# A vision tower on one Trainium2 core: the second normalised h turned through DRAM and VectorE, with its FFN two tiles later

## The chip, the cores and the metric

The kernel runs on one core of a Trainium2 chip. The metric is the device time of one launch in microseconds (us); lower is better. A core has TensorE (PE; its weight loads are shown as PEld), VectorE (DVE), ScalarE (ACT), GpSimd (POOL) and SyncE (SP), each with its own instruction queue that runs in order, and 16 DMA engines. Engines wait for each other by semaphores.

## What is computed

64 images of 224x224 pixels with 3 channels are cut into 16x16 patches: 196 tokens an image, 256 channels. Cut to what matters:

```
h = patches @ W.T + b + position                       # 64 x 196 x 256
x = layernorm(h)
q, k = relu(x @ Wq.T) / 4, relu(x @ Wk.T) / 4          # 16 heads of 16 channels
out = rmsnorm(q @ (k.T @ v)) * silu(x @ Wu.T)
h = h + out @ Wo.T
x2 = layernorm(h)                                      # "the normalised second h"
acts = gelu(x2 @ input_patterns.T).mean over tokens    # 64 x 2048, "the FFN" below
h = h + (one row per image, from acts by three top-k stages)
```

All products run in pairs of rounded high and low parts (three products for each), so every operand that is turned is also split in two.

## The kernel before

Two parts run one after the other: `tower` (everything up to `acts`, about 1395 us) and `route` (the top-k stages and the last sum). The change touches `tower` alone.

The tower goes through 32 pairs of images (392 tokens). One round of its loop is one run of the list `ORDER` (line 252): each engine walks the same list of steps and issues what it has for a step, so the list sets every engine's queue. `kvu0` to `kvu5` and `q` are the projections, `kv` and `heads` the attention, `tok` and `turn_h` the next pair's embedding and its turning, `b` and `o` the splitting and turning of pixels of a later pair, `wo` the output projection with the residual sum, `norm` the second normalisation.

`f0` to `f15` are the 16 FFN tiles, 128 patterns each, six products of 392 columns on TensorE (line 545), then GELU with a sum over tokens on ScalarE (line 669). They belong to the pair of the round before and are spread over the round as filling between the steps of the attention, whose results need other engines. Four PSUM banks hold FFN tiles in turn.

x2 is made at `norm` by VectorE (line 847) in the layout tokens x channels, in the tile `work` (a part of `shared`). The FFN needs channels x tokens. At `turn_x`, just ahead of `f15`, TensorE turns it by eight transposes against an identity (`turn_tokens`, line 511) into two PSUM banks; ScalarE copies these out as the rounded high part (`high`, line 660), VectorE subtracts it to make the low part (`low`, line 824). `q` waits for this, since it uses the same banks, and `f0` of the next round.

GpSimd has only small things to do: 1/sqrt of the variances, `rstd_of_h2` at `wo` for x2 and `rstd_of_h` at `turn_h` for the next pair's first normalisation (lines 893 to 907). SyncE loads pixels (line 122) and stores the second h into DRAM (line 337) for `route`.

`FIRST` and `FINAL` are the lists for the first and the last pair. In `FIRST` the patterns' weights are turned into SBUF from `pat_nat`, a 2 MB tile that is not used after that.

Of the kernel before, what the change touches and what calls it, by code (L numbers as in the profile page):

```python
# [34 lines left out]
KEY_ROUNDS = 8  # L35
PAIR = 2


def passes(a_hi, a_lo, b_hi, b_lo):

    return ((a_hi, b_hi), (a_hi, b_lo), (a_lo, b_hi))


# [5 lines left out]
class Shapes:  # L49
    def __init__(self, x, tok_w, wq, patterns, process_w, process_v, output_w):  # L50
        self.images, self.chans, self.height, self.width = x.shape
        self.dim, patch_dim = tok_w.shape
        self.patch = 16
        assert patch_dim == self.chans * self.patch ** 2
        self.rows = self.height // self.patch
        self.cols = self.width // self.patch
        self.tokens = self.rows * self.cols
        self.tile = self.tokens // 2
        self.ptok = PAIR * self.tokens
# [10 lines left out]
        assert self.ptok <= 512 and self.tile <= P and self.halves == 2  # L70


# [51 lines left out]

def tower(nc, s, w, loaded_pixels, tok_w, tok_b, pos, mats, patterns, h2_dram):
    with ExitStack() as ctx:
# [48 lines left out]

        h2_stored = [sem(f"h2_stored{n}") for n in range(2)]

        tok_in, pat_in, bias_in, bias_made = sem("tok_in"), sem("pat_in"), sem("bias_in"), sem("bias_made")
# [17 lines left out]
        for d in range(s.halves):  # L196
            for g in range(s.in_tiles // 4):
                groups.append(("pat", [pat_nat[:, 4 * g + e, d * P:(d + 1) * P] for e in range(4)],
                               [t[:, d, 4 * g * P:4 * (g + 1) * P] for t in w.pat]))
# [35 lines left out]
        def flat(ap):  # L235
            return ap.rearrange("p t d -> p (t d)")

        HALF_P = P // 2

        def half_p(u):  # L240
# [10 lines left out]

        ORDER = [(step.rstrip("0123456789"), int("0" + step.lstrip("abcdefghijklmnopqrstuvwxyz_")))
                 for step in (
            "kvu0 kvu1 q f0 kvu2 o0 kvu3 f1 kvu4 o1 kvu5 f2 kv o2 f3 f4 heads tok f5 b0 f6 b1 f7 turn_g "
            "f8 b2 f9 wo b3 f10 norm turn_h f11 b4 f12 b5 f13 f14 turn_x f15 keep").split()]
        for kind, count in (("f", FFN), ("o", CHANS), ("b", s.ksubs)):
            assert [n for what, n in ORDER if what == kind] == list(range(count))
        FIRST = [(step.rstrip("0123456789"), int("0" + step.lstrip("abcdefghijklmnopqrstuvwxyz_OB")))
                 for step in (
            "O0 kvu0 O1 kvu1 O2 q B0 B1 f0 B2 kvu2 B3 B4 kvu3 B5 f1 kvu4 o0 kvu5 f2 kv o1 o2 f3 f4 heads tok f5 b0 f6 b1 "  # L260
            "f7 turn_g f8 b2 f9 wo b3 f10 norm turn_h f11 b4 f12 b5 f13 f14 turn_x f15 keep").split()]
        for kind, count in (("f", FFN), ("o", CHANS), ("b", s.ksubs), ("O", CHANS), ("B", s.ksubs)):
            assert [n for what, n in FIRST if what == kind] == list(range(count))
        FINAL = [(step.rstrip("0123456789"), int("0" + step.lstrip("abcdefghijklmnopqrstuvwxyz_"))) for step in (
            "kvu0 kvu1 q f0 kvu2 kvu3 f1 kvu4 kvu5 f2 kv f3 heads f4 f5 f6 f7 f8 turn_g f9 f10 f11 wo f12 norm f13 f14 "
            "f15 turn_x keep").split()]
        assert [n for what, n in FINAL if what == "f"] == list(range(FFN))
        LAST = s.pairs - 1

        def run_pair(steps, i, j, before=True, after=True, later=True):  # L270

            for what, n in FIRST if not before else FINAL if not (after or later) else ORDER:
                if what in ("O", "B"):
                    if what.lower() in steps:
                        steps[what.lower()](1, 1, n)
                    continue
                if what == "f" and not before and n % 2 == 0 and "pat" in steps:
                    steps["pat"](PAT_GROUPS[n // 2])
                if what not in steps:
                    continue  # L280
                if what in ("f", "keep"):
                    if before:
                        steps[what](2 * i + j - 1, (j + 1) % 2, n)
                elif what in "ob":
# [10 lines left out]
        def run_all(eng, steps):  # L295
            if "start" in steps:
                steps["start"]()
            run_pair(steps, 0, 0, before=False)
            run_pair(steps, 0, 1)
# [5 lines left out]
            for what, n in ORDER:  # L305
                if what in ("f", "keep") and what in steps:
                    steps[what](LAST, 1, n)

# [14 lines left out]
        def _(sp):  # L323
# [28 lines left out]
            for j in range(2):  # L352
                load(2 + j, j)
            with sp.Fori(0, s.quads - 2) as i:
                for j in range(2):
# [9 lines left out]
        def _(pe):  # L365
# [136 lines left out]

            def turn_tokens(p, made, turned, banks, free):

                pe.wait_ge(made, 2 * p + 2)
                for m in range(s.halves):
                    if free is not None:
                        pe.wait_ge(free, 2 * p + 3 + m)
                    for img in range(PAIR):
                        for t in range(2):  # L510
                            last = pe.transpose(gb[banks[m]][:, tok_cols(img, t)],
                                                work[:, img, t, m * P:(m + 1) * P], w.ident[0:T, 0:T])
                    last.then_inc(turned, 1)

            def turn_g(i, j, _):
                p = 2 * i + j

                is_last = isinstance(p, int) and p == s.pairs - 1
                turn_tokens(p, g_made, g_turned, TOK, None if is_last else h_t_made)

# [15 lines left out]
            def ffn(p, par, f):  # L536
# [17 lines left out]

                "turn_x": lambda i, j, _: turn_tokens(2 * i + j, x2_made, x2_turned, X2, None),
            })

        @block.scalar
        def _(act):
# [96 lines left out]
            def high(p, turned, used, per, banks, dst, made):  # L656
                since(act, used, per * p)
                for m in range(s.halves):
                    act.wait_ge(turned, 2 * p + m + 1)
                    act.activation(dst[:, m], gb[banks[m]][:, 0:T2], ACT.Copy).then_inc(made, 1)  # L660

            def gelu(p, par, f):
# [11 lines left out]
                "b": split_pixels, "tok": tok, "turn_h": copy_h, "q": q_relu, "kvu": k_and_v_or_tanh,  # L674
                "heads": squares, "f": gelu,
                "turn_g": lambda i, j, _: high(2 * i + j, g_turned, wo_done, 2, TOK, g_ts[0], g_high),
# [4 lines left out]
        def _(dve):  # L681
# [169 lines left out]
            def keep_sums(p, par, _):  # L851
# [7 lines left out]
                "o": turn_pixels, "b": split_pixels, "tok": tok, "turn_h": h_moments, "kvu": finish_gate, "kv": mask_kv,  # L859
                "heads": norm_and_gate, "wo": residual, "norm": normalise, "keep": keep_sums,  # L860
                "turn_g": lambda i, j, _: low(2 * i + j, g_high, TOK, g_ts, g_low),
                "turn_x": lambda i, j, _: low(2 * i + j, x2_high, X2, x2_ts, x2_low),
# [3 lines left out]
        def _(pool):  # L866
# [42 lines left out]
            def rstd_of_h2(i, j, _):  # L909
                p = 2 * i + j  # L910
                apart(pool, moments_made, 2 * p + 2, x2_made, 2 * p)
                power(p, 1, 5).then_inc(rstd2_made, 1)

            run_all(pool, {
                "start": lambda: rstd_of_h(0, 0), "turn_h": rstd_of_h, "wo": rstd_of_h2,
            })
# [606 lines left out]
```

## Time and profile before

| | |
|---|---|
| median of three runs | 1616.19 us (1615.31 to 1616.75) |
| span of the profiled execution, first to last instruction | 1612.5 us |
| TensorE busy | 1509.2 us |
| VectorE, ScalarE, GpSimd busy | 945.8, 929.7, 121.0 us |
| DMA | 99.50 MB |

The median lies 3.7 us above the span of the profiled execution; that is what lies around the span. A profile shows for each instruction when it ran, on which engine, with the line of the kernel, and what ended the idle time before it. TensorE's products are pipelined: each is shown for 0.34 us while the next starts 0.18 us after it, so what counts is the pitch from start to start. A share of busy time is an average over stages; what a change of one stage is worth is read in that stage.

### The profile page before, as it was taken

Reading aid. Unit: us, or ns where it says so; the run is one execution under the profiler, and the core shown is the slowest. Engines: PE = TensorE matmul, PEld = TensorE weight load, DVE = VectorE, ACT = ScalarE, POOL = GpSimd, SP = SyncE. Lnnn points to the kernel's source line nnn. Section 1 sums busy time; section 2 is a strip of 40 time slices with the busy share of each in tenths; the row PEclk is TensorE's granted clock in tenths of the full one; section 3 lists DMA queues with packets and bytes.
Section 4 is the critical chain, followed back from the end, with each engine's and each line's share of the span. In section 5 each row is a group of like instructions: output and inputs, shape, how many; then the busy total and the mean of one; then the engine's idle time right before and its main releaser. Section 6 shows DMA issues by size and latency. Waiting matters only on the chain. (4 is left out here: it accounts for less than half of the span.)

```text
span 1612.5 us, 34269 instructions
## 1 busy us (share of the span) xinstructions
PE 1509.2 (94%) x10968; PEld 1411.5 (88%) x10968; DVE 945.8 (59%) x2448; ACT 929.7 (58%) x3299; POOL 121.0 (8%) x246
## 2 busy tenths in 40 slices
PE   8899999999999999999999999999999999776781
PEld 7799999999999999999999999999999998763670
DVE  6755666555555555555556556556665544375676
ACT  5566666666666666666666666666666655670330
POOL 2000000000000000000000000000000000000000
PEclk9999999999999999999999999999999999997795
DMA  9311111111111111111111111111110000268007
GB/s 211 76 46 46 45 44 44 44 44 39 40 44 44 44 44 44 44 44 40 40 39 39 39 39 39 44 44 44 44 44 10 10 7 8 86 215 328 1 1 319
DMA packets 53246, 99.50 MB, mean 62 GB/s; under 512 B 16721, under 2 KB 35665, under 8 KB 52177
## 3 DMA queue, kind: packets, MB, share of 16 engines
q1 hardware_dynamic: 52272, 98.22, 20.6%
q10 hardware_dynamic: 928, 0.69, 0.2%
q8 instruction: 27, 0.44, 0.1%
q14 instruction: 19, 0.15, 0.0%
HBM read 73.17 MB, written 25.69 MB: 61 GB/s over the span
## 5 line engine op out<-in xcount | busy, mean ns | idle before, releaser
L669 ACT ACTIVATE ffn<-ffn 128x196 f32<-128x196 f32 x1024 | 329.4, 322 | 208.3 <-PE ffn L545 207.8
L545 PE MATMUL ffn<-x_t_hi,pat_w_hi 128*128 128x392 f32 x1024 | 361.4, 353 | 1.4 <-DVE x_t_lo L824 1.4
L545 PE MATMUL ffn<-x_t_lo,pat_w_hi 128*128 128x392 f32 x1024 | 348.4, 340 | 0.0
L545 PE MATMUL ffn<-x_t_hi,pat_w_lo 128*128 128x392 f32 x1024 | 348.4, 340 | 0.0
L760 DVE SCALAR_TENSOR_TENSOR shared<-shared,gen 98x512 f32<-98x512 f32 x64 | 44.0, 688 | 276.2 <-ACT shared L642 276.2
L545 PEld LDWEIGHTS ffn<-x_t_hi,pat_w_hi 128*128 128x128 f32 x1024 | 192.9, 188 | 5.7 <-DVE x_t_lo L824 1.6
L545 PEld LDWEIGHTS ffn<-x_t_lo,pat_w_hi 128*128 128x128 f32 x1024 | 194.2, 190 | 1.2
L669 ACT ACTIVATION_READ_ACCUMULATOR ffn<-ffn 128x1 f32 x1024 | 193.8, 189 | 0.0
L545 PEld LDWEIGHTS ffn<-x_t_hi,pat_w_lo 128*128 128x128 f32 x1024 | 192.8, 188 | 0.0
L473 PE MATMUL gen<-qkvu_w_hi,h_t_hi 128*98 128x512 f32 (+1 forms) x512 | 171.8, 336 | 0.2 <-issue 0.2
L473 PE MATMUL gen<-qkvu_w_lo,h_t_hi 128*98 128x512 f32 (+1 forms) x512 | 171.8, 336 | 0.0
L473 PE MATMUL gen<-qkvu_w_hi,h_t_lo 128*98 128x512 f32 (+1 forms) x512 | 171.8, 335 | 0.0
L728 DVE TENSOR_TENSOR patch_lo<-pixels,patch_hi 128x392 fp32r<-128x392 f32 x192 | 103.9, 556 | 57.8 <-ACT patch_hi L601 57.8
L424 PE MATMUL gen<-patch_hi,tok_w_hi 128*128 128x392 f32 x372 | 129.2, 347 | 0.0
L424 PE MATMUL gen<-patch_hi,tok_w_lo 128*128 128x392 f32 x372 | 127.2, 342 | 0.0
L424 PE MATMUL gen<-patch_lo,tok_w_hi 128*128 128x392 f32 x372 | 126.4, 340 | 0.0
L608 ACT ACTIVATE h_t_hi<-gen,bias 128x392 fp32r<-128x392 f32 x64 | 37.7, 588 | 140.4 <-PE gen L424 140.4
L893 POOL TENSOR_SCALAR rstd<-moments 98x4 f32<-98x4 f32 x64 | 21.6, 338 | 1212.3 <-DVE moments L740 1133.9
L722 DVE STREAM_TRANSPOSE pixels<-raw 128x448 f32<-128x448 f32 x192 | 108.4, 615 | 0.9
L601 ACT ACTIVATE patch_hi<-pixels 128x392 fp32r<-128x392 f32 x192 | 99.6, 522 | 5.4 <-DVE pixels L722 5.4
L473 PEld LDWEIGHTS gen<-qkvu_w_hi,h_t_lo 128*98 128x98 f32 x512 | 83.3, 163 | 16.8
L473 PEld LDWEIGHTS gen<-qkvu_w_lo,h_t_hi 128*98 128x98 f32 x512 | 83.3, 163 | 14.4
(215 smaller groups left out, 2809.9 us busy)
## 6 DMA issues: line engine op xcount, KB each, us to landing
raw<-in_x_dram SPq DMA_DIRECT2D x752, 56.0 KB, 2.0
h_dram<-h SPq DMA_DIRECT2D x128, 98.0 KB
process_nat<-ocess_input_weights_dram SPq DMA_DIRECT2D x8, 1024.0 KB, 4.9
process_t<-h_dram SPq DMA_DIRECT2D x8, 896.0 KB, 10.5
out_dram<-process_t SPq DMA_DIRECT2D x8, 896.0 KB, 6.2
h_early<-h_dram SPq DMA_DIRECT2D x4, 896.0 KB, 12.3
out_dram<-h_early SPq DMA_DIRECT2D x3, 896.0 KB, 4.5
pat_nat<-_ffn_input_patterns_dram SPq DMA_DIRECT2D x1, 2048.0 KB, 10.1
```

Of the source, the lines that this page charges most:

```text
L424: last = pe.matmul(gb[TOK[m]][:, 0:T2], a[:, ks, m * P:(m + 1) * P], b[:, ks], start=n == 0, stop=n == 3 * s.ksubs - 1)
L473: last = pe.matmul(into, a[:, d, tok_cols(img, t)], b[:, d, cols], start=n == 0, stop=n == 3 * s.halves - 1)
L545: last = pe.matmul(fb[f % FFN_BANKS][:, 0:T2], a[:, d, f * P:(f + 1) * P], b[:, d, :], start=n == 0, stop=n == 3 * s.halves - 1)
L601: act.activation(patch_part(patch[0], ks), turned_pixels(ks), ACT.Copy).then_inc(patch_high, 1)
L608: act.activation(h_ts[0][:, m], gb[TOK[m]][:, 0:T2], ACT.Identity, bias=w.bias[:, m:m + 1])
L669: last = act.activation(cols, cols, ACT.Gelu, accum_out=gelu_sum[:, par, at:at + 1])
L722: last = dve.transpose(pixels[:, 2 * c + h], raw[:, slot, h].rearrange("p i w j -> p w i j"))
L728: dve.tensor_tensor(patch_part(patch[1], ks), turned_pixels(ks), view(patch_part(patch[0], ks)), ALU.subtract).then_inc(patch_low, 1)
L760: dve.scalar_tensor_tensor(flat(gate[:, img]), flat(gate[:, img]), 1.0, gb[(0, 3)[img]][0:T, :], ALU.add, ALU.mult).then_inc(gate_made, 1)
L893: pool.tensor_scalar(rstd[:, which], moments[:, which, :, 1], LN_EPS, None, ALU.add).then_inc(pool_step, 1)
```

## The change

x2 is no longer turned by TensorE, but for the last pair. A new step `norm_out`, last in a round, has GpSimd store `work` into a scratch tensor in DRAM (`x2_dram`), wait until that has landed, and load it back in four DMAs into the freed `pat_nat`, as blocks of 28 tokens on 28 of 32 partitions and 64 channels in a row. In the next round, step `xt`, VectorE turns it in 32x32 blocks, even channels into one half and odd ones into the other (the pattern weights are turned with the same split of channels). At `xs` ScalarE makes the high part and VectorE the low part, both now out of SBUF. The FFN of a pair starts two tiles later: its first tile takes the place of the third, and its last two (`F14`, `F15`) run in the round after, behind `q` and `kvu3`. The first round has no FFN tile and the second two fewer; the last round has two more.

```diff
@@ turning in blocks, in the place of pat_nat
+        TURN_WORDS = s.blocks * s.halves * BLOCK
+        turning = pat_nat[:].rearrange("p t d -> p (t d)")
+        x2_runs = turning[:, 0:TURN_WORDS].rearrange("p (t f) -> p t f", t=s.blocks)
+        x2_t = turning[:, TURN_WORDS:2 * TURN_WORDS].rearrange("p (h t j) -> p h t j", h=s.halves, t=s.blocks)
@@ the list of steps
-            "kvu0 kvu1 q f0 kvu2 o0 kvu3 f1 kvu4 o1 kvu5 f2 kv o2 f3 f4 heads tok f5 b0 f6 b1 f7 turn_g "
-            "f8 b2 f9 wo b3 f10 norm turn_h f11 b4 f12 b5 f13 f14 turn_x f15 keep").split()]
+            "kvu0 kvu1 q xt F14 kvu2 o0 kvu3 xs F15 kvu4 o1 kvu5 f0 kv o2 keep f1 f2 heads tok f3 b0 f4 b1 f5 turn_g "
+            "f6 b2 f7 wo b3 f8 norm turn_h f9 b4 f10 b5 f11 f12 f13 norm_out")
...
-            "kvu0 kvu1 q f0 kvu2 kvu3 f1 kvu4 kvu5 f2 kv f3 heads f4 f5 f6 f7 f8 turn_g f9 f10 f11 wo f12 norm f13 f14 "
-            "f15 turn_x keep").split()]
+            "kvu0 kvu1 q xt F14 kvu2 kvu3 xs F15 kvu4 kvu5 f0 kv f1 keep heads f2 f3 f4 f5 f6 f7 turn_g f8 f9 f10 wo "
+            "f11 f12 norm f13 f14 f15 turn_x keep_last")
@@ q on TensorE
-                    since(pe, x2_low, 2 * p - 1 + m)
@@ squares on ScalarE, which write over work
-                since(act, x2_turned, 2 * p)
+                since(act, x2_stored, 16 * p)
@@ ScalarE, at xs
+            def high_of_x2(p):
+                act.wait_ge(x2_turned, 2 * p + 2)
+                since(act, ffn_done, FFN * p)
+                for m in range(s.halves):
+                    act.activation(by_run(x2_ts[0][:, m]), x2_t[:, m, :, 0:s.run], ACT.Copy).then_inc(x2_high, 1)
@@ VectorE, at xt and xs
+            def turn_x2(p):
+                dve.wait_ge(x2_in, 16 * GROUPS * (p + 1))
+                since(dve, x2_high, 2 * p)
+                since(dve, x2_low, 2 * p)
+                for m in range(s.halves):
+                    dve.transpose(x2_t[:, m], x2_runs[:, :, m::2]).then_inc(x2_turned, 1)
+
+            def low_of_x2(p):
+                for m in range(s.halves):
+                    dve.wait_ge(x2_high, 2 * p + m + 1)
+                    dve.tensor_tensor(by_run(x2_ts[1][:, m]), x2_t[:, m, :, 0:s.run], view(by_run(x2_ts[0][:, m])),
+                                      ALU.subtract).then_inc(x2_low, 1)
@@ GpSimd, at norm_out
+                apart(pool, x2_made, 2 * p + 2)
...
+                pool.dma_start(x2_dram[j].rearrange("(i t p) d -> p i t d", i=PAIR, t=2), work).then_inc(x2_stored, 16)
+                apart(pool, x2_stored, 16 * (p + 1))
+                runs = x2_dram[j].rearrange("(t r) (g f) -> g r t f", r=s.run, g=GROUPS)
+                for g in range(GROUPS):
+                    pool.dma_start(x2_runs[g * BLOCK:g * BLOCK + s.run], runs[g]).then_inc(x2_in, 16)
```

How the queues change is seen at two places. The first is GpSimd's queue from the second normalisation of a pair to that of the next, before (here for the pair behind the loop, in the same order as in it): `rstd_of_h2`, `rstd_of_h`, and `rstd_of_h2` of the next pair.

```order
L893 TENSOR_SCALAR rstd<-moments 98x4 [waits x2_made,moments_made]
L896 TENSOR_TENSOR rstd<-rstd,minus_half 98x4 [waits pool_step]
L893 TENSOR_SCALAR rstd<-moments 98x4 [waits squares_made,moments_made]
L896 TENSOR_TENSOR rstd<-rstd,minus_half 98x4 [waits pool_step]
L904 TENSOR_SCALAR rstd_half<-rstd 98x4 [waits pool_step]
L905 TENSOR_TENSOR rstd_sq<-rstd 98x4
L907 TENSOR_SCALAR rstd_sq_half<-rstd_sq 98x4 [waits pool_step]
```

And the same place after the change.

```order
L957 TENSOR_SCALAR rstd<-moments 98x4 [waits x2_made,moments_made]
L960 TENSOR_TENSOR rstd<-rstd,minus_half 98x4 [waits pool_step]
L957 TENSOR_SCALAR rstd<-moments 98x4 [waits squares_made,moments_made]
L960 TENSOR_TENSOR rstd<-rstd,minus_half 98x4 [waits pool_step]
L968 TENSOR_SCALAR rstd_half<-rstd 98x4 [waits pool_step]
L969 TENSOR_TENSOR rstd_sq<-rstd 98x4
L971 TENSOR_SCALAR rstd_sq_half<-rstd_sq 98x4 [waits pool_step]
L985 DMA x_dram<-shared 98x4x256 [waits x2_made]
L989 DMA pat_nat<-x_dram 28x14x64 [waits x2_stored]
L989 DMA pat_nat<-x_dram 28x14x64 x3
```

The store and the four loads stand behind the five instructions of `rstd_of_h`, though x2 itself was made before these.

The second place is VectorE's queue from the end of one round into the next, before: the low parts of x2 close the round, and the gate of `kvu2` and the pixel transposes open the next.

```order
L824 TENSOR_TENSOR x2_t_lo<-gen0,x2_t_hi 128x392 [waits x2_high]
L824 TENSOR_TENSOR x2_t_lo<-gen1,x2_t_hi 128x392 [waits x2_high]
L852 REGISTER_ALU
L854 ISA [waits gelu_done]
L854 COPY acts<-gelu_sum 128x16x2
L760 SCALAR_TENSOR_TENSOR shared<-shared,gen0 98x512 [waits tanh_made]
L722 STREAM_TRANSPOSE pixels<-raw 128x448 [waits raw_in3,patch_low,patch_high]
L722 STREAM_TRANSPOSE pixels<-raw 128x448
```

And after the change (`pat_nat` is now the tile of blocks).

```order
L882 STREAM_TRANSPOSE pat_nat<-pat_nat 128x448 [waits x2_low,x2_high,x2_in]
L882 STREAM_TRANSPOSE pat_nat<-pat_nat 128x448
L810 SCALAR_TENSOR_TENSOR shared<-shared,gen0 98x512 [waits tanh_made]
L772 STREAM_TRANSPOSE pixels<-raw 128x448 [waits raw_in3,patch_low,patch_high]
L772 STREAM_TRANSPOSE pixels<-raw 128x448
L887 TENSOR_TENSOR x2_t_lo<-pat_nat,x2_t_hi 128x392 [waits x2_high] x2
```

The new transposes, which wait for the loads, stand ahead of the gate and the pixels, and the low parts behind both.

## Rows read from the trace of the kernel before

**Rows 1.** The page, busy us (share of the span) and instructions.

```profile
PE 1509.2 (94%) x10968; PEld 1411.5 (88%) x10968; DVE 945.8 (59%) x2448; ACT 929.7 (58%) x3299; POOL 121.0 (8%) x246
```

**Rows 2.** Windows: length, busy us of PE, PEld, DVE, ACT, POOL, granted clock, DMA share, GB/s.

```profile
400.00:800.00 400.00, 400.00 (x2729) 379.45 (x2729) 230.94 (x597) 251.06 (x937) 35.58 (x70) 1.00 0.16 42
```

**Rows 3.** Timeline of TensorE over one beat: start us, duration, instruction.

```profile
404.63 0.35 PE L545 MATMUL ffn<-x_t_hi,pat_w_lo 128*128 128x392 f32 x1
404.82 0.84 PE L511 MATMUL gen<-ident,shared 98*128 98x98 f32 x8
...
405.70 0.34 PE L545 MATMUL ffn<-x_t_lo,pat_w_hi 128*128 128x392 f32 x1
...
419.21 0.34 PE L545 MATMUL ffn<-x_t_hi,pat_w_hi 128*128 128x392 f32 x1
...
446.95 0.84 PE L511 MATMUL gen<-ident,shared 98*128 98x98 f32 x8
```

**Rows 4.** Timeline of GpSimd in the same beat, rstd_of_h.

```profile
405.99 0.34 POOL L893 TENSOR_SCALAR rstd<-moments 98x4 f32<-98x4 f32 x1 [3.47 <-DVE moments L740]
406.42 1.20 POOL L896 TENSOR_TENSOR rstd<-rstd,minus_half 98x4 f32<-98x4 f32 x1
...
408.42 0.22 POOL L907 TENSOR_SCALAR rstd_sq_half<-rstd_sq 98x4 f32<-98x4 f32 x1 [0.20 <-POOL rstd_sq L905]
```

**Rows 5.** Timeline of VectorE in the same beat.

```profile
402.56 1.38 DVE L847 TENSOR_SCALAR shared<-h,moments,rstd 98x256 f32<-98x256 f32 x4 [1.24 <-POOL rstd L896]
...
407.31 1.04 DVE L824 TENSOR_TENSOR x_t_lo<-gen,x_t_hi 128x392 fp32r<-128x392 f32 x2 [0.59 <-ACT x_t_hi L660]
408.50 0.19 DVE L854 COPY acts<-gelu_sum 128x32 f32 x1 [0.15 <-ACT ffn L669]
415.03 0.69 DVE L760 SCALAR_TENSOR_TENSOR shared<-shared,gen 98x512 f32<-98x512 f32 x1 [6.34 <-ACT shared L642]
...
422.52 1.17 DVE L722 STREAM_TRANSPOSE pixels<-raw 128x448 f32<-128x448 f32 x2
```

**Rows 6.** Timeline of ScalarE in the same beat.

```profile
406.78 0.89 ACT L660 ACTIVATE x_t_hi<-gen 128x392 fp32r<-128x392 f32 x2 [1.00 <-PE ffn L545]
```

**Rows 7.** SyncE's DMA issues by line: ns min/median/max, first and last start us.

```profile
L337 SPq DMA_DIRECT2D h_dram<-h x128: 808/812/985, 63.4 to 1370.5; - x128
...
L122 SPq DMA_DIRECT2D raw<-in_x_dram x752: 315/316/2281, 6.5 to 1187.5; - x188
```

**Rows 8.** Timeline of SyncE at the start, the issue of pat_nat.

```profile
24.71 0.43 SPq L351 DMA_DIRECT2D pat_nat<-_ffn_input_patterns_dram  x1
```

**Rows 9.** Waits of SyncE: us in total, times, longest; the tower's last.

```profile
SPq L362 <- DMA h_dram<-h: 2.4, 1, 2.4
```

**Rows 10.** The page, DMA issues: KB each, median us from issue to landing.

```profile
raw<-in_x_dram SPq DMA_DIRECT2D x752, 56.0 KB, 2.0
```

**Rows 11.** DMA packets, MB, share: 1371 to 1372 (h2); 1393.8 to 1394.6 (216 B rows).

```profile
q1 hardware_dynamic: 118, 0.11, 38.5%
...
q1 hardware_dynamic: 145, 0.04, 38.3%
```

**Rows 12.** Timeline of TensorE, startup and last pair; the bracket is the wait before.

```profile
67.67 0.89 PE L511 MATMUL gen<-ident,shared 98*128 98x98 f32 x8 [2.88 <-DVE shared L847]
...
1358.55 0.89 PE L511 MATMUL gen<-ident,shared 98*128 98x98 f32 x8 [1.71 <-DVE shared L816]
...
1359.70 0.53 PE L545 MATMUL ffn<-x_t_hi,pat_w_lo 128*128 128x392 f32 x1
...
1362.97 0.37 PE L545 MATMUL ffn<-x_t_hi,pat_w_hi 128*128 128x392 f32 x1
```

**Rows 13.** Windows, columns as in rows 2.

```profile
66.00:70.00 4.00, 2.33 (x15) 1.88 (x16) 3.62 (x14) 1.32 (x3) 0.55 (x2) 1.00 0.26 75
...
1360.00:1361.00 1.00, 1.00 (x4) 1.00 (x4) 0.77 (x2) 0.09 (x1) 0.00 (x0) 0.50 0.06 16
...
1395.00:1400.00 5.00, 1.34 (x26) 1.38 (x27) 4.30 (x9) 3.09 (x10) 0.38 (x1) 0.71 0.97 392
```

More of the change, by code:

```diff
@@ L58, in __init__ @@
         self.tile = self.tokens // 2
+        self.run = 28
+        self.blocks = PAIR * self.tokens // self.run
         self.ptok = PAIR * self.tokens
@@ L70, in __init__ @@
         assert self.ptok <= 512 and self.tile <= P and self.halves == 2
+        assert self.run <= BLOCK and self.run * self.blocks == self.ptok and self.dim == 2 * P
 class Weights:
@@ L197, in tower @@
             for g in range(s.in_tiles // 4):
-                groups.append(("pat", [pat_nat[:, 4 * g + e, d * P:(d + 1) * P] for e in range(4)],
+                groups.append(("pat", [half_columns(pat_nat[:, 4 * g + e], d) for e in range(4)],
                                [t[:, d, 4 * g * P:4 * (g + 1) * P] for t in w.pat]))
@@ L258, in tower @@
[L258 to L263, printed above, removed]
@@ L264, in tower, with order @@
-        FINAL = [(step.rstrip("0123456789"), int("0" + step.lstrip("abcdefghijklmnopqrstuvwxyz_"))) for step in (
-            "kvu0 kvu1 q f0 kvu2 kvu3 f1 kvu4 kvu5 f2 kv f3 heads f4 f5 f6 f7 f8 turn_g f9 f10 f11 wo f12 norm f13 f14 "
-            "f15 turn_x keep").split()]
-        assert [n for what, n in FINAL if what == "f"] == list(range(FFN))
+        def order(text):
+            return [(step.rstrip("0123456789"), int("0" + step.lstrip("abcdefghijklmnopqrstuvwxyz_OBF")))
+                    for step in text.split()]
@@ new lines, in tower @@
+        LATE = 2
+        ORDER = order(
+            "kvu0 kvu1 q xt F14 kvu2 o0 kvu3 xs F15 kvu4 o1 kvu5 f0 kv o2 keep f1 f2 heads tok f3 b0 f4 b1 f5 turn_g "
+            "f6 b2 f7 wo b3 f8 norm turn_h f9 b4 f10 b5 f11 f12 f13 norm_out")
+        FIRST = order(
+            "O0 kvu0 O1 kvu1 O2 q B0 B1 p0 B2 kvu2 B3 B4 kvu3 B5 p1 kvu4 o0 kvu5 p2 kv o1 o2 p3 heads tok p4 b0 b1 "
+            "p5 turn_g b2 wo b3 p6 norm turn_h p7 b4 b5 norm_out")
+        FINAL = order(
+            "kvu0 kvu1 q xt F14 kvu2 kvu3 xs F15 kvu4 kvu5 f0 kv f1 keep heads f2 f3 f4 f5 f6 f7 turn_g f8 f9 f10 wo "
+            "f11 f12 norm f13 f14 f15 turn_x keep_last")
@@ L268, in tower, with run_pair @@
+        for steps, kinds in ((ORDER, (("f", FFN - LATE), ("o", CHANS), ("b", s.ksubs))), (FINAL, (("f", FFN),)),
+                             (FIRST, (("o", CHANS), ("b", s.ksubs), ("O", CHANS), ("B", s.ksubs), ("p", 8)))):
+            for kind, count in kinds:
+                assert [n for what, n in steps if what == kind] == list(range(count))
+        assert [n for what, n in ORDER if what == "F"] == list(range(FFN - LATE, FFN))
         LAST = s.pairs - 1
-        def run_pair(steps, i, j, before=True, after=True, later=True):
+        def run_pair(steps, i, j, before=2, after=True, later=True):
@@ L276, in run_pair @@
                     continue
-                if what == "f" and not before and n % 2 == 0 and "pat" in steps:
-                    steps["pat"](PAT_GROUPS[n // 2])
+                if what == "p":
+                    if "pat" in steps:
+                        steps["pat"](PAT_GROUPS[n])
+                    continue
+                if what == "F":
+                    if before == 2 and "f" in steps:
+                        steps["f"](2 * i + j - 2, j, n)
+                    continue
+                if what == "keep_last":
+                    if "keep" in steps:
+                        steps["keep"](2 * i + j - 1, (j + 1) % 2, n)
+                    continue
                 if what not in steps:
                     continue
-                if what in ("f", "keep"):
-                    if before:
-                        steps[what](2 * i + j - 1, (j + 1) % 2, n)
+                if what == "keep":
+                    if before == 2:
+                        steps[what](2 * i + j - 2, j, n)
+                elif what == "f":
+                    steps[what](2 * i + j - 1, (j + 1) % 2, n)
+                elif what in ("xt", "xs"):
+                    steps[what](2 * i + j - 1)
                 elif what in "ob":
@@ L297, in run_all @@
                 steps["start"]()
[L298 to L299 removed]
+            run_pair(steps, 0, 0, before=0)
+            run_pair(steps, 0, 1, before=1)
             with eng.Fori(1, s.quads - 1) as i:
@@ L304, in run_all @@
                 run_pair(steps, s.quads - 1, j, after=j == 0, later=False)
-            for what, n in ORDER:
-                if what in ("f", "keep") and what in steps:
-                    steps[what](LAST, 1, n)
+            if "f" in steps:
+                for n in range(FFN):
+                    steps["f"](LAST, 1, n)
+            if "keep" in steps:
+                steps["keep"](LAST, 1, 0)
         def since(eng, semaphore, value):
@@ L353, in _ @@
                 load(2 + j, j)
-            with sp.Fori(0, s.quads - 2) as i:
+            for j in range(2):
+                load(j + 4, j)
+                store(0, j)
+            with sp.Fori(1, s.quads - 2) as i:
                 for j in range(2):
@@ L501, in heads, with turn_tokens @@
                     last.then_inc(heads_done, 1)
-            def turn_tokens(p, made, turned, banks, free):
+            def turn_tokens(p, made, turned, banks, free, columns):
                 pe.wait_ge(made, 2 * p + 2)
@@ L518, in turn_g @@
                 is_last = isinstance(p, int) and p == s.pairs - 1
-                turn_tokens(p, g_made, g_turned, TOK, None if is_last else h_t_made)
+                turn_tokens(p, g_made, g_turned, TOK, None if is_last else h_t_made, whole_columns)
             def wo(i, j, _):
@@ L553, in _ @@
                 "heads": heads, "wo": wo, "f": ffn, "turn_g": turn_g,
-                "turn_x": lambda i, j, _: turn_tokens(2 * i + j, x2_made, x2_turned, X2, None),
+                "turn_x": lambda i, j, _: turn_tokens(2 * i + j, x2_made, x2_turned, X2, None, half_columns),
             })
```

31 lines of the change are left out of this document (22 added, 9 removed).

## The prediction, made before the changed kernel ran

> **What bounds the kernel now.** I read the page's busy shares first: TensorE is busy for 94% of the span [rows 1]. The windows by stage say where it is not: in the stretch 400 to 800 us it is busy for 400.00 of 400 us at a full granted clock, while VectorE and ScalarE are busy for 230.94 and 251.06 us [rows 2]. So the tower's loop is bound by TensorE alone. The timeline of TensorE then gives the beat: the transposes of the normalised second h start at 404.82 and again at 446.95, so a pair takes 42.13 us, with no gap [rows 3]. In such a loop a removed TensorE instruction is worth its place in the stream, and any wait of TensorE costs its whole length. The other engines matter only by how late they deliver; for that I read the timelines of GpSimd, VectorE and ScalarE in the same beat [rows 4 to 6].
>
> **What is removed.** Per pair, eight 98x98 transposes on TensorE. The last product before them starts at 404.63, the second one after them at 405.70; without them the second would start two pitches of 0.18 later, at 404.99 [rows 3]. They cost 0.70 us of stream. 31 of the 32 pairs lose them; for 30 this lies in the gapless loop: 30 x 0.70 = 21 us. Pair 0's stand in the startup behind 2.88 us in which TensorE waits for the normalised tile [rows 12]; up to 3.5 us more can go there. At the end, the last pair's round takes two FFN tiles more and can fill TensorE's wait of 1.71 us before turn_g [rows 12], while pair 1's round has two fewer. I take 4 us for both ends. Gain: 25 us.
>
> The order around it stays: between normalise and the end of a round stand three FFN tiles as before (f11 f12 f13 for f13 f14 f15), and F14, F15, f0 take the places of f0, f1, f2. keep moves behind o2, a copy of 0.19 us [rows 5] that no one waits for. The old reading of PSUM by ScalarE and VectorE becomes a reading of SBUF of the same shape; I cost that at nothing, since both engines have over a third of the beat free.
>
> **What is added, and its deadline.** Per pair: one store of 392 rows of 1 KB, a wait for it, four loads of 392 runs of 256 B each, two VectorE transposes. None is on TensorE, but f0 waits for their result. f0 stands where f2 stood, at 419.21 [rows 3], now 0.70 earlier: 418.5. The chain begins later than one would think. normalise ends at 403.94 [rows 5], but on GpSimd the store stands behind rstd_of_h of the next pair, whose last instruction ends at 408.42 + 0.22 = 408.6 [rows 4]. The store can't be issued before.
>
> At the far end, say the last load lands at T. VectorE then turns two halves (two block transposes of the same 128x448 shape take 1.17 us). Then, in its queue, come the gate of kvu2 (0.69) and the two pixel transposes of o0 (1.17), and only then the two subtractions that make the low part (1.04) [rows 5]; ScalarE's two copies (0.89 [rows 6]) run beside the gate and o0. Sum: T + 4.1 us until f0 may start. When the loads are late, everything behind xt in VectorE's queue is late with them (gate, o0, the mask), and ScalarE stands at xs with F15's gelu and kvu4's and kvu5's copies behind it; TensorE itself runs on until f0. Then it has f0 ahead of kv, six pitches or 1.1 us, on top of VectorE's 1.04 us of subtractions, in which ScalarE makes up the gelu and kvu4's copies; I cost the rest at nothing, and at 1 us a pair at most if that cover is too thin.
>
> So TensorE doesn't wait if T is at most 418.5 - 4.1 = 414.4, that is if the way through DRAM, D, takes at most 5.8 us from 408.6. Beyond that, the stall per pair is S = D - 5.8, on the path in full, 31 times.
>
> **The price of the way through DRAM.** No GpSimd DMA is in the trace. Its nearest kin on SyncE: the last store of h2, 98 rows of 1 KB, was issued in 0.81 us and landed 2.4 us after that, 3.2 in all [rows 7, 9]; a pixel load of 16 rows was issued in 0.32 us and landed at 2.0, so 1.7 after its issue [rows 7, 10]. A packet of a 1 KB store takes 0.385 x 16 us / 118 = 52 ns of a DMA engine, one of the load of 216 B rows 0.383 x 16 x 0.8 us / 145 = 34 ns [rows 11].
> - Lower bound, the issue hidden: the store has 392/16 = 24.5 packets on an engine instead of 6, so 3.2 + 18.4 x 0.052 = 4.2 us; the loads, 1568/16 = 98 packets on an engine, 2.0 + 98 x 0.034 = 5.3 us. D = 9.5, S = 3.7.
> - Upper bound, issue growing with rows: from 16 to 98 rows SyncE's issue grows by 0.49 us, 6 ns a row, so 2.6 us for 392 rows. Store 2.6 + 2.4 = 5.0; four loads one after the other 10.4 + 1.7 = 12.1. D = 17.1, S = 11.3.
> - Between them: pat_nat, 2048 rows, was issued in 0.43 us [rows 8], so rows alone don't cost SyncE; but GpSimd is the slower issuer by the rows, its power of a 98x4 tile takes 1.20 us [rows 4]. I take 1.5 us per DMA, the middle: the store stays at 4.2, the loads take 6.0 + 1.7 = 7.7. D = 11.9, S = 6.1 us.
>
> The Trainium skill speaks against the issuer too: "DMA: Bandwidth & Descriptors", section Specifications, has about 1 us to the first byte for GpSimd's queue and about 0.6 for SyncE's. By that each of the two hops would be 0.4 us longer, some 25 us in all, an estimate from that page; no row here shows it, and the sum doesn't use it.
>
> **The clock.** After its wait of 1.71 us at 1356.8, TensorE was granted 0.50, its lower level of 1.2 GHz [rows 12, 13]: ten products from 1359.70 to 1362.97 took 0.327 us each instead of 0.178, 1.5 us lost. After the wait of 2.88 us that ended at 67.67 the clock stayed at 1.00 [rows 12, 13]. So a fall is not certain; I count it for each stall, 1.5 us, since a stall of 6 us is longer than either of these waits.
>
> **Sum.** 31 x (6.1 + 1.5) - 25 = 211 us. The span of 1612.5 becomes 1823; the median lies 3.7 us above the span, 1616.2 + 211 = 1827 us.
>
> **Rivals.**
> 1. Hidden after all, faster. If a DMA costs only its landing and its bytes, D = 2 x 2.0 + 2 x 401 KB at 392 GB/s, the rate of one stretch of large loads [rows 13], is 6.0 us; S = 0.2 and the time 1616 + 6 - 25 = 1597. It decides at S = 25/31 = 0.8, D = 6.6. For it: a round leaves 14.6 us between normalise and f0, and nothing else moves data between 408 and 417. Against it: small packets at 34 and 52 ns, and GpSimd's queue order that gives 4.7 of the 14.6 us away. Chance 0.08. The Trainium skill has this as a rule in "DMA: Bandwidth & Descriptors", Anatomy of one DMA: 2.0 us plus bytes over 436 GB/s per GpSimd DMA; by it D = 5.8, and the estimate is 1591; no GpSimd DMA in this trace tests it.
> 2. Late, but the clock holds: 31 x 6.1 - 25 = 164, 1780 us; with the lower bound of D as well 31 x 3.7 - 25 = 90, 1706. Inside my range; part of the forecast's 0.80.
> 3. The issue on GpSimd is the bound: at 12 ns a row, twice SyncE's growth, four loads are issued in 19.6 us, D = 28.6, S = 22.8, 1616 + 31 x 24.3 - 25 = 2344 us. For it: five tiny instructions of GpSimd, from 405.99 to 408.6, take 2.6 us [rows 4]. Against it: nothing in the trace shows an issue that grows with rows beyond 6 ns. Chance of anything above the range 0.07.
> 4. Late by little, D between 6.6 and 9: 1620 to 1700, 0.03. Within 0.2% (3 us, about what a measurement of this kernel can tell from no change): 0.02. That the change doesn't do what it says, turn_x left in the loop or f0 still at its old place: the order rules both out.
>
> **How the numbers follow.** Forecast 0.80 with its own bounds: low 1706 from the lower D at full clock, high 31 x (11.3 + 1.5) - 25 = 372, 1988, from the upper D. The range 1700 to 1990 holds just that; the faster case (0.08), the same (0.02), a little late (0.03) and above (0.07) are left out, 0.20 together. Faster 0.08, same 0.02, slower 0.90.
>
> **What would show it.** In the new trace: TensorE waits at the FFN line for the low part of x2, about 6 us and 31 times, and a beat near 49.5 us; VectorE waits for a DMA before its new block transposes; GpSimd's store is issued about 4.7 us after normalise; windows behind the stall show a clock of 0.5. I am wrong if TensorE stays gapless (then D was under 5.8), if the wait sits at another line, or if the clock stays at 1.00 after waits of 6 us. Then the step that failed is D, the deadline, or the clock, in that order of likelihood.

## The result, and the profile after

The changed kernel takes 1780.03 us (median of four runs, 1776.7 to 1782.23), the kernel before 1616.47 on the same chip: a ratio of 1.1008, interval 1.0994 to 1.1023. It is 163.6 us slower; 1827 was predicted, inside a range of 1700 to 1990. Its profiled execution spans 1777.1 us.

The page's busy shares, which answer to [rows 1]:

```profile
PE 1556.4 (88%) x10720; PEld 1448.0 (81%) x10720; DVE 969.6 (55%) x2510; ACT 917.2 (52%) x3299; POOL 230.0 (13%) x401
```

TensorE has 248 instructions fewer, the eight transposes of 31 pairs, and yet more busy time than before: products that run at the lower clock are shown longer. The windows of the same stretch as in [rows 2] (length, busy us of PE, PEld, DVE, ACT, POOL, granted clock, DMA share, GB/s) show the loop:

```profile
400.00:800.00 400.00, 365.31 (x2354) 343.83 (x2351) 212.90 (x550) 220.66 (x836) 63.55 (x108) 0.96 0.19 55
```

TensorE was busy for 400.00 of these 400 us before and is now for 365.31. The waits of the whole span (us in total, times, longest) name who is late. These are the waits along the chain from the store to TensorE:

```profile
DVE pat_nat L882 <- DMA pat_nat<-x_dram: 367.3, 31, 12.6
...
ACT x_t_hi L710 <- DVE pat_nat L882: 130.3, 31, 5.0
PE ffn L589 <- DVE x_t_lo L887: 115.8, 31, 4.5
POOL pat_nat L989 <- DMA x_dram<-shared: 104.2, 29, 3.9
```

VectorE's 367.3 us and ScalarE's 130.3 cost nothing by themselves; the 115.8 us of TensorE do. They are 3.74 us a pair, 31 times, at the FFN line, for the low part of x2, as the prediction's last part asked. One beat shows the way. GpSimd's timeline, which answers to [rows 4] (start us, duration, line, instruction, the wait before it):

```profile
408.27 0.22 POOL L971 TENSOR_SCALAR rstd_sq_half<-rstd_sq 98x4 f32<-98x4 f32 x1 [0.20 <-POOL rstd_sq L969]
409.69 0.86 POOL L985 DMA_DIRECT2D x_dram<-shared  x1 [1.20 <-issue]
414.07 2.65 POOL L989 DMA_DIRECT2D pat_nat<-x_dram  x4 [3.52 <-DMA x_dram<-shared]
```

VectorE's in the same beat, which answers to [rows 5]:

```profile
402.42 1.38 DVE L910 TENSOR_SCALAR shared<-h,moments,rstd 98x256 f32<-98x256 f32 x4 [1.25 <-POOL rstd L960]
...
419.14 1.17 DVE L882 STREAM_TRANSPOSE pat_nat<-pat_nat 128x448 f32<-128x448 f32 x2 [12.57 <-DMA pat_nat<-x_dram]
420.24 0.65 DVE L810 SCALAR_TENSOR_TENSOR shared<-shared,gen 98x512 f32<-98x512 f32 x1
420.81 1.15 DVE L772 STREAM_TRANSPOSE pixels<-raw 128x448 f32<-128x448 f32 x2
421.89 1.00 DVE L887 TENSOR_TENSOR x_t_lo<-pat_nat,x_t_hi 128x392 fp32r<-128x392 f32 x2
```

And TensorE's, which answers to [rows 3]:

```profile
423.02 0.69 PE L589 MATMUL ffn<-x_t_hi,pat_w_hi 128*128 128x392 f32 x1 [4.51 <-DVE x_t_lo L887]
```

x2 is ready at 403.8. The store waits until 409.69, the loads until 414.07, VectorE until 419.14, f0 until 423.02; TensorE would have been there at 423.02 - 4.51 = 418.51. So the way through DRAM takes 419.14 - 408.49 = 10.65 us from the end of rstd_of_h in this pair, or 9.45 from the store's own start; between the two lies a gap of 1.2 us in which nothing that the profile shows holds GpSimd up. That gap is not typical: over the 31 stores it is 13.2 us in sum, 0.4 on average, 0.35 to 0.54 in 29 pairs and 1.20 in two. From its start to VectorE the way has a median of 9.48 us, so D, as the prediction counts it, is about 9.9. Over the pairs the stall lies between 2.3 and 4.5 us.

The DMA issues by line (ns min/median/max) and the page's time from issue to landing (KB each, median us) price the parts:

```profile
L985 POOL DMA_DIRECT2D x_dram<-shared x31: 855/855/996, 74.1 to 1497.9; - x31
L989 POOL DMA_DIRECT2D pat_nat<-x_dram x124: 666/666/688, 78.4 to 1504.5; - x124
x_dram<-shared POOLq DMA_DIRECT2D x31, 392.0 KB, 3.8
pat_nat<-x_dram POOLq DMA_DIRECT2D x124, 98.0 KB, 2.9
```

The clock falls behind the stall. Windows of 1 us in the same beat, columns as above:

```profile
416.00:418.00 2.00, 2.00 (x14) 1.70 (x13) 0.00 (x0) 0.00 (x0) 0.72 (x2) 1.00 0.57 142
423.00:424.00 1.00, 0.98 (x3) 0.98 (x4) 1.00 (x3) 0.41 (x2) 0.00 (x0) 0.50 0.37 93
...
426.00:427.00 1.00, 1.00 (x24) 1.00 (x20) 0.00 (x0) 0.14 (x2) 0.00 (x0) 0.50 0.41 122
427.00:428.00 1.00, 1.00 (x9) 0.88 (x6) 0.61 (x2) 0.00 (x0) 0.00 (x0) 0.66 0.23 79
428.00:429.00 1.00, 1.00 (x8) 1.00 (x7) 0.97 (x3) 0.23 (x1) 0.00 (x0) 1.00 0.46 122
```

TensorE ran at 1.00, waited 4.51 us, and then had 0.50, its 1.2 GHz, until about 427.7, 4.7 us behind the start of f0. Read in the same way behind each of the 31 stalls, the clock was low behind 28 and stayed at 1.00 behind three (of 3.38, 3.36 and 2.39 us).

What a fall costs can be read from the starts of f0 in successive rounds:

```profile
470.13 0.44 PE L589 MATMUL ffn<-x_t_hi,pat_w_hi 128*128 128x392 f32 x1 [3.38 <-DVE x_t_lo L887]
...
515.88 0.44 PE L589 MATMUL ffn<-x_t_hi,pat_w_hi 128*128 128x392 f32 x1 [4.05 <-DVE x_t_lo L887]
```

From 423.02 to 470.13 it is 47.11 us; less the wait of 3.38, TensorE took 43.73 for a pair. From 470.13, behind which the clock held, to 515.88 it is 45.75, less 4.05: 41.70. So that fall cost 2.0 us. Over the loop, 25 rounds with a fall take 43.89 on average, the two without one 41.70. In a kernel with no gap (the first below) the same products start 41.52 and 41.43 us apart by turns, 41.47 on average, so a wait costs about 0.2 us above its own length even where the clock holds.

### The profile page after: what moved, and what is told of

It is laid out like the page before. It is cut to its first block and busy times, and to the rows that moved or that the text cites. A ratio compares the mean times of both kernels' runs of the same rounds, so it can differ in the third digit from the quotient of the medians.

```text
span 1777.1 us, 34026 instructions
## 1 busy us (share of the span) xinstructions
PE 1556.4 (88%) x10720; PEld 1448.0 (81%) x10720; DVE 969.6 (55%) x2510; ACT 917.2 (52%) x3299; POOL 230.0 (13%) x401
## 5 line engine op out<-in xcount | busy, mean ns | idle before, releaser
L589 PE MATMUL ffn<-x_t_hi,pat_w_hi 128*128 128x392 f32 x1024 | 380.4, 371 | 117.2 <-DVE x_t_lo L887 115.8
L589 PE MATMUL ffn<-x_t_lo,pat_w_hi 128*128 128x392 f32 x1024 | 361.9, 353 | 0.0
L589 PE MATMUL ffn<-x_t_hi,pat_w_lo 128*128 128x392 f32 x1024 | 361.0, 353 | 0.0
L589 PEld LDWEIGHTS ffn<-x_t_hi,pat_w_hi 128*128 128x128 f32 x1024 | 204.0, 199 | 129.7 <-ACT ffn L719 58.7
L882 DVE STREAM_TRANSPOSE pat_nat<-pat_nat 128x448 f32<-128x448 f32 x62 | 36.3, 624 | 367.3 <-DMA pat_nat<-x_dram 367.3
L589 PEld LDWEIGHTS ffn<-x_t_lo,pat_w_hi 128*128 128x128 f32 x1024 | 206.2, 201 | 1.2
L589 PEld LDWEIGHTS ffn<-x_t_hi,pat_w_lo 128*128 128x128 f32 x1024 | 203.2, 198 | 0.0
L517 PEld LDWEIGHTS gen<-qkvu_w_hi,h_t_hi 128*98 128x98 f32 x512 | 84.3, 165 | 18.7 <-ACT q_t L668 5.3
```

What stands on the lines that cost most here:

```text
L517: last = pe.matmul(into, a[:, d, tok_cols(img, t)], b[:, d, cols], start=n == 0, stop=n == 3 * s.halves - 1)
L589: last = pe.matmul(fb[f % FFN_BANKS][:, 0:T2], a[:, d, f * P:(f + 1) * P], b[:, d, :], start=n == 0, stop=n == 3 * s.halves - 1)
L882: dve.transpose(x2_t[:, m], x2_runs[:, :, m::2]).then_inc(x2_turned, 1)
```

## The experiments

The theory behind the prediction: TensorE waits because the way through DRAM starts late (behind rstd_of_h) and is long, and each wait lowers its clock. The rivals: the new work of VectorE and ScalarE costs something too; it is not the order but the issuer, GpSimd, that is slow; what stands behind xt in VectorE's queue is the cause.

**Is it the DRAM way at all, and what are the transposes worth?** e1_no_dram: GpSimd's store, its wait and its loads go, and with them ScalarE's wait, ahead of its squares, for the store's landing; VectorE turns what lies in the blocks.

```diff
@@ GpSimd, at norm_out
-                if isinstance(p, int) and p == LAST:
-                    return
+                return
@@ VectorE, at xt
-                dve.wait_ge(x2_in, 16 * GROUPS * (p + 1))
```

> Leaves out the store, its wait and the four loads: VectorE turns whatever lies in the tile of blocks, so the FFN works on wrong numbers; all else stays. Theory A (the extra time is TensorE's wait for x2 on its way through DRAM, about 3.7 us a pair, and the low clock behind it): the wait at f0 is gone, the beat is 41.4 us, the time about 1590 us (31 x 0.70 and some 3 us at the ends below 1616). Rival B (the new work on VectorE and ScalarE, two block transposes and copies out of SBUF, delays the low part by itself): a wait at f0 of more than 1 us stays, the time is over 1630 us.

Measured: 1594.13 us (1593.1 to 1595.81) against 1615.19 before, ratio 0.9863 (0.9847 to 0.988). The window of 400 to 800:

```profile
400.00:800.00 400.00, 400.00 (x2704) 379.70 (x2703) 245.93 (x627) 250.66 (x942) 34.23 (x68) 1.00 0.16 44
```

TensorE has no gap. All of the loss is the DRAM way, and VectorE's and ScalarE's new instructions cost nothing. The beat is 41.47 us against 42.13 before [rows 3], so the transposes were worth 0.66 us a pair, 30 x 0.66 = 20 of the 21 us gained. What is left for the ends, 1 us, lies within the interval. One of the waits of this kernel shows why the 4 us forecast for the ends did not come:

```profile
PE gen L517 <- ACT q_t L668: 4.9, 1, 4.9
```

This wait is at 76.5 us, in the second pair, for a copy of ScalarE that was no wait of the kernel before. It takes the place of the 2.88 us of [rows 12] and of 0.89 more behind it. By the lists, the FFN tiles that moved two places later had stood there and covered it; no run puts one back.

**Is it the order in GpSimd's queue?** e2_early_store: the store is issued as soon as normalise is done, ahead of rstd_of_h; wait and loads stay.

```diff
@@ GpSimd: turn_x in two
+            def store_x(i, j, _):
+                apart(pool, x2_made, 2 * p + 2)
+                pool.dma_start(x2_dram[j]..., work).then_inc(x2_stored, 16)
...
-                "turn_h": rstd_of_h, "wo": rstd_of_h2, "norm_out": turn_x,
+                "turn_h": rstd_of_h, "wo": rstd_of_h2, "norm": store_x, "norm_out": turn_x,
```

> GpSimd issues the store at norm, ahead of rstd_of_h, and the loads where they were. Theory A with GpSimd's queue order as its cause: the store starts some 4 us earlier and lands (3.8 us) while rstd_of_h runs, the loads are issued from about 408.7 instead of 412 to 414 in the old beat and land 4.9 us later, 0.8 us ahead of what f0 needs: no wait, 1590 to 1600 us. Rival C (the two hops through DRAM are too long wherever they start): with the loads still behind rstd_of_h and the landing of the store, the wait at f0 shrinks by less than 2 us, and the time stays above 1690 us.

Measured: 1598.17 us (1593.01 to 1601.28), ratio 0.9877 (0.9856 to 0.9898): faster than both kernels, and 17 us below the one before. GpSimd's timeline, and VectorE's:

```profile
403.45 0.85 POOL L983 DMA_DIRECT2D x_dram<-shared  x1 [2.06 <-DVE shared L910]
...
407.95 2.76 POOL L994 DMA_DIRECT2D pat_nat<-x_dram  x4 [0.41 <-issue]
```

```profile
412.92 1.17 DVE L882 STREAM_TRANSPOSE pat_nat<-pat_nat 128x448 f32<-128x448 f32 x2 [7.31 <-DMA pat_nat<-x_dram]
...
415.67 1.00 DVE L887 TENSOR_TENSOR x_t_lo<-pat_nat,x_t_hi 128x392 fp32r<-128x392 f32 x2
```

From the store's start to VectorE it is 9.47 us, as long as in the changed kernel (9.45). Only the start is earlier, by some 6 us of the beat. The low part ends at 416.67 and TensorE begins f0 at 417.36 without a wait: 0.7 us of margin. So the way is as long as predicted at its lower bound, and it is hidden once five small instructions no longer stand ahead of it, but barely. TensorE's waits for x2 in the loop are not quite gone:

```profile
PE ffn L589 <- DVE x_t_lo L887: 0.7, 2, 0.4
```

**What is the clock's share?** e3_fill: TensorE runs 18 products of 392 columns into f0's own bank ahead of its wait for x2, so that it is not idle. The wait for that bank's GELU moves ahead of them.

```diff
@@ TensorE, ahead of f0
+                        for _ in range(18):
+                            pe.matmul(fb[0][:, 0:T2], w.pat[0][:, 0, 0:P], w.qkvu[0][:, 0, 0:T2], start=True, stop=True)
                     pe.wait_ge(x2_low, 2 * p + 2)
```

> TensorE runs 18 products of 392 columns into the bank of f0 (3.2 us, overwritten by f0) ahead of its wait for x2; nothing arrives earlier. If the low clock behind the wait is worth about 2.5 us in 28 of 31 pairs: it stays at 1.00, the time falls by 60 to 70 us to about 1712. If it is worth the 1.5 us of the prediction: about 1738. If the low clock costs nothing of its own, or the fill delays f0: 1780 or more.

Measured: 1719.06 us (1716.5 to 1720.67), ratio 1.0636 (1.0617 to 1.0655), with no clock fall behind f0. The waits that were left:

```profile
PE ffn L592 <- DVE x_t_lo L890: 14.7, 22, 1.4
```

The data came no earlier, and 61 us went all the same: 61 / 28 = 2.2 us for each fall, as the beats above have it (43.89 - 41.70). The spans close with it: 1777.1 of the changed kernel less 1592.9 of e1_no_dram is 184.2, and 115.8 of stall, 31 x 0.23 of restart and 28 x 2.19 of lower clock are 184.2 too. These parts are read from the beats of the same two profiles, so their sum shows only that nothing else was lost; it is e3_fill that shows the clock's price by itself.

**What stands ahead of the low part?** e4_o0_later: the pixel transposes of o0 stand behind xs in the list.

```diff
-            "kvu0 kvu1 q xt F14 kvu2 o0 kvu3 xs F15 kvu4 o1 kvu5 f0 ..."
+            "kvu0 kvu1 q xt F14 kvu2 kvu3 xs F15 o0 kvu4 o1 kvu5 f0 ..."
```

> The pixel transposes of o0 stand behind xs in VectorE's queue instead of ahead of it. Theory A with the far end as worked out (xt, gate, o0, low): the low part comes 1.17 us earlier, 31 x 1.17 = 36 us, about 1744 us, or down to 1680 if fewer pairs then see the low clock. If ScalarE's copies or the gate set the low part's time instead of o0: within 10 us of 1780.

Measured: 1732.12 us (1730.79 to 1737.06), ratio 1.0727 (1.0705 to 1.0749), 22 falls. The waits:

```profile
PE ffn L589 <- ACT ffn L719: 81.4, 28, 3.7
PE ffn L589 <- DVE x_t_lo L887: 7.7, 3, 3.1
```

The stall is 89.1 us in sum, 2.9 a pair; of the 48 us between the spans 27 are stall, and the rest is the clock, which fell less often and, by the rounds, more cheaply. The profile now names a GELU of ScalarE for 28 of the waits, but it is not the cause. One beat (VectorE, ScalarE, TensorE):

```profile
406.67 1.04 DVE L887 TENSOR_TENSOR x_t_lo<-pat_nat,x_t_hi 128x392 fp32r<-128x392 f32 x2
...
407.56 0.18 ACT L719 ACTIVATION_READ_ACCUMULATOR ffn<-ffn 128x1 f32 x1
...
407.85 0.69 PE L589 MATMUL ffn<-x_t_hi,pat_w_hi 128*128 128x392 f32 x1 [3.71 <-ACT ffn L719]
```

The low part ends at 407.71 and this GELU, that of F15, at 407.74, so it is the last event on a semaphore that f0 waits for. But f0 asks for the GELU that frees its bank, that of f12 (line 585 of this kernel), which stands in ScalarE's queue ahead of all steps of this round. It is still the low part that releases f0, 0.14 us after its end, as in the changed kernel (422.89 to 423.02). The low part ends 2.8 to 2.9 us behind the start of VectorE's transposes, against 3.75 in the changed kernel. So VectorE's o0 was worth some 0.9 us a pair, not the whole 1.17: in this beat VectorE's gate ends at 406.57, and the low part then waits 0.1 us for ScalarE's first copy.

**Order or issuer?** e5_sp_all: SyncE issues store and loads, behind its four stores of the second h; GpSimd has no DMA.

```diff
@@ SyncE, behind store(i, j); GpSimd's turn_x goes
+            def by_dram(i, j):
+                sp.wait_ge(x2_made, 2 * p + 2)
+                sp.dma_start(x2_dram[j]..., work).then_inc(x2_stored, 16)
+                sp.wait_ge(x2_stored, 16 * (p + 1))
+                for g in range(GROUPS):
+                    sp.dma_start(x2_runs[g * BLOCK:g * BLOCK + s.run], runs[g]).then_inc(x2_in, 16)
```

> The store of x2, the wait for its landing and the four loads move from GpSimd's queue to SyncE's, behind the four stores of the second h; nothing of the data or of the other queues changes. Theory of the order in the queue (what hurts is that the store stands behind rstd_of_h, and any issuer that is free at the end of normalise would do): the store is issued at about 404 instead of 409.7, the way through DRAM of 9.7 to 10.7 us ends at about 414, the latest landing without a stall was 414.4; TensorE waits for f0 at most 0.3 us a pair, about 1594 to 1605 us. Theory of the issuer (GpSimd's DMAs are slow in themselves and the order is a side matter): this kernel should beat the one that only moves GpSimd's store ahead of rstd_of_h (1598.17) by 5 us or more. Rival against: SyncE's four stores of h2 and its pixel loads delay the store beyond 408; then 1700 or more.

e7_sp_loads: only wait and loads move to SyncE; the store stays with GpSimd behind rstd_of_h.

```diff
@@ as above, without SyncE's wait for x2_made and its store; GpSimd keeps these two
```

> Only the four loads, with their wait for the store, move to SyncE; the store stays on GpSimd behind rstd_of_h, so the order problem stays. Theory of the order: the chain still starts at 409.7 and only the issue can shrink, from 2.65 us for four loads to at least 4 x 0.32 us; the wait for f0 (3.7 us a pair) shrinks to 2.4 at best, and a clock fall follows each: 1735 to 1785 us. Theory of the issuer (a hop by GpSimd starts 0.4 us later than one by SyncE): one of two hops moves, 12 us less than 1780 with equal issue, about 1768. If SyncE's issue of such loads grows with their rows (6 ns for each of 392 rows, 2.4 us each), the loads take 9.4 us to issue, the wait grows by 6.8 us a pair: about 1990.

Measured: e5_sp_all 1594.19 us (1593.81 to 1594.22) against 1615.36, ratio 0.9872 (0.9855 to 0.9888). e7_sp_loads 1699.9 us (1691.95 to 1704.86), ratio 1.0511 (1.0481 to 1.054). SyncE's timeline in e5_sp_all:

```profile
400.65 0.35 SPq L401 DMA_DIRECT2D x_dram<-shared  x1
404.34 1.79 SPq L407 DMA_DIRECT2D pat_nat<-x_dram  x4
```

and VectorE's behind it:

```profile
408.51 1.17 DVE L898 STREAM_TRANSPOSE pat_nat<-pat_nat 128x448 f32<-128x448 f32 x2 [5.08 <-DMA pat_nat<-x_dram]
```

From store to VectorE this is 7.86 us in this beat, against 9.45 by GpSimd in the beat above. The medians of the 31 pairs are 7.80 and 9.48: 3.36 instead of 4.41 for the store, 4.32 instead of 5.03 for the loads. So the issuer counts as well, 1.7 us of the way. It hardly shows in the time: e5_sp_all and e2_early_store have overlapping intervals, since TensorE waits for x2 nowhere in the first and for 0.7 us in the second. The expected 5 us between them are not shown. e7_sp_loads, which keeps the order and changes the issuer of one hop, has this wait:

```profile
PE ffn L603 <- DVE x_t_lo L901: 73.8, 31, 3.7
```

That is 2.4 us a pair instead of 3.74, as the theory of the order had at best. The rest is the price of the order: with both hops issued by GpSimd, but the store early, 0.7 us was left in the whole run (e2_early_store). But the time fell below the 1735 us expected, because the clock held behind 16 of the 31 stalls. Two stalls of nearly one length show it, with the next one to measure by (TensorE's timeline):

```profile
852.11 0.69 PE L603 MATMUL ffn<-x_t_hi,pat_w_hi 128*128 128x392 f32 x1 [2.34 <-DVE x_t_lo L901]
...
897.53 0.44 PE L603 MATMUL ffn<-x_t_hi,pat_w_hi 128*128 128x392 f32 x1 [2.32 <-DVE x_t_lo L901]
...
941.80 0.44 PE L603 MATMUL ffn<-x_t_hi,pat_w_hi 128*128 128x392 f32 x1 [2.49 <-DVE x_t_lo L901]
```

Behind the first the granted clock was 0.50, behind the second 1.00. Less the wait at its end, the first round took 45.42 - 2.32 = 43.10 us and the second 44.27 - 2.49 = 41.78: this fall cost 1.3 us. In this kernel the rounds with a fall come in two sizes, ten of 43.1 to 43.2 and five of 44.4 to 44.6; in the changed kernel most are near 44. The size goes with the time for which the clock stays low behind f0. Two falls of the changed kernel (windows, columns as above; f0 at 87.15 and at 608.06):

```profile
87.10:93.20 6.10, 6.05 (x44) 5.48 (x45) 3.30 (x7) 1.83 (x5) 0.00 (x0) 0.50 0.41 113
```

```profile
608.00:608.50 0.50, 0.44 (x2) 0.45 (x3) 0.50 (x2) 0.45 (x2) 0.00 (x0) 1.00 0.36 108
609.00:611.00 2.00, 2.00 (x23) 1.55 (x24) 0.58 (x2) 0.76 (x4) 0.00 (x0) 0.50 0.35 99
612.00:613.00 1.00, 1.00 (x6) 1.00 (x7) 0.96 (x3) 0.00 (x0) 0.00 (x0) 1.00 0.33 90
```

At the first the clock had fallen before f0 began and stayed low for 6.0 us behind its start; without the wait at its end the round took 135.40 - 87.15 - 3.90 = 44.35 us. At the second the clock fell after f0 had begun and was back before 612; that round took 654.82 - 608.06 - 3.58 = 43.18. Over the 65 rounds with a fall in the changed kernel, e4_o0_later and e7_sp_loads, the loss is about 0.43 us for each us of low clock behind the start of f0.

**Is there more to gain?** e6_early_o0: the early store and the later o0 together (both edits above).

> GpSimd's store stands ahead of rstd_of_h, and the pixel transposes of o0 stand behind the low part of x2 in VectorE's queue. With the early store alone (1598.17) no wait for x2 was left in the loop, so o0's place should be worth nothing by then: 1593 to 1600, the same as with the early store alone. If the early store had only just met the deadline and late rounds still cost, 3 to 4 us less than 1598.

Measured: 1593.78 us (1593.23 to 1595.24), ratio 0.9872 (0.9855 to 0.9888), the same as e5_sp_all and as e1_no_dram, which has no DRAM way at all. The better versions end where TensorE's own work does. That e2_early_store's median is 4 us above them is within the overlap of the intervals. Its profiled execution spans 7.6 us more than that of e6_early_o0: the two waits for x2, 0.7 us, show that its margin is too thin in some rounds, 1.9 us lie in `route`, which no edit touched, and the rest is not explained.

## Why the prediction was right, and which terms were off

- **Bound and mechanism.** TensorE alone bound the loop; each wait at f0 costs its whole length. Right: e1_no_dram has no gap, and the waits stand at the FFN line 31 times.
- **What is removed.** 0.70 us a pair, 21 us in the loop: nearly right, 0.66 and 20 by e1_no_dram. Of the 4 us at the ends 1 at most is seen; a wait of 4.9 us for ScalarE took the place of those that went.
- **The order in GpSimd's queue.** "The store can't be issued before" the end of rstd_of_h: right, and it decides the sign, by e2_early_store and e5_sp_all.
- **The far end.** T + 4.1 us worked out, 3.88 measured (419.14 to 423.02). The cover behind f0 held: the waits show none of TensorE at kv.
- **The way through DRAM: the step that was mis-sized.** "I take 1.5 us per DMA, the middle" of two bounds; issue took 0.86 us for the store and 0.67 for a load. D was 11.9 by that, and is 10.65 in the beat shown, but about 9.9 on average; the lower bound was 9.5. The stall was 3.74 us a pair, next to the lower bound's 3.7, not 6.1.
- **The clock: mis-sized the other way.** 1.5 us a fall, from ten products of [rows 12], 31 times. That is the smaller size seen in e7_sp_loads (43.1 - 41.7); in the changed kernel a fall cost 2.2 us on average (its beats, and e3_fill) and came 28 times. The ten products were the whole of that one fall; most falls of the changed kernel kept the clock low for longer behind the wait. A fall for each stall, as counted, is more than the traces show: 28 of 31 at waits of 3.7 us on average, 15 of 31 at 2.4 (e7_sp_loads); and length alone does not decide, as a wait of 3.38 us was followed by 1.00 and one of 2.33 by 0.50. The 0.2 us of restart behind each wait were not in the sum. The "beat near 49.5 us" is 42.13 - 0.70 + 6.1 + 1.5 = 49.0 by the prediction's own terms; the beats measured lie between 45.6 and 48.6.
- **Together.** The stalls are 31 x (6.1 - 3.74) = 73 us less than forecast, the clock 61 - 46 = 15 more, the restarts 7 more, the ends 4 more: -47, and 211 - 47 = 164, the measured difference. The second rival's 1780 us, a longer way at full clock, has the measured time by accident: its stall of 6.1 us and its held clock are both refuted. That the forecast lies within 47 us is in part luck too: the stall was put too high and the clock too low.
- **The two hops, by issuer and by bytes.** Measured, a hop by GpSimd was 1.1 us (store) and 0.7 us (loads) longer than one by SyncE, by the medians. The Trainium skill, "DMA: Bandwidth & Descriptors", Specifications, has about 1 us to the first byte for GpSimd's queue and about 0.6 for SyncE's. That is the right side, and about half the size here. From issue to landing the store took 3.8 us and a load 2.9, and the whole way 9.5, so the first rival's 6.0 is refuted. The Trainium skill, "DMA: Bandwidth & Descriptors", Anatomy of one DMA, has as a rule 2.0 us plus bytes over 436 GB/s per GpSimd DMA, which would give 2.9 us for the store and 2.2 for a load, an estimate from that page. The measured 3.8 and 2.9 decide against it here.

## What to carry to other kernels

Work that is taken off the bounding engine and sent by another way is worth its gain only if its result lands before that engine comes to need it: work out the deadline first, from the start of the transfer as its queue allows it, not as its data do. Here the same transfer, issued some 6 us earlier in the queue, turned a loss of 164 us into a gain of 17. Add to each wait of TensorE the price of the lower clock behind it, and give that price a range: one fall read from the kernel before was a cheap one.

## What was not expected of the hardware

- The issue of one DMA differs by issuer: 0.86 us (store) and 0.67 us (load) on GpSimd, 0.35 and 0.44 on SyncE, for the same transfers. SyncE's stores of 98 rows of the second h take 0.81 [rows 7], more than this store of 392.
- Between rstd_of_h and the store, GpSimd stood for 0.35 to 0.54 us in 29 pairs, and for 1.20 us in two, with nothing that the profile shows.
- Waits of 2.3 us were followed by either clock, 0.50 or 1.00, in one execution; with waits near 3.7 us, 28 of 31 were followed by the lower. A fall cost 1.3 to 1.5 or 1.9 to 2.8 us, by how long the clock stayed low behind the start of f0: about 0.43 us for each us. What decides whether and when it falls is open.
- A wait cost 0.2 us beyond its length at a held clock; part of it is the first product behind it, shown for 0.44 us instead of 0.34.
